# Plain attention: the router's rows spread in two parts of tokens, the second behind the next pass's rows of maxima

### What is the reference?

```python
# L2 attention: 16 heads of 8, no mask
dot = jnp.einsum('bqhs,bkhs->bhqk', queries, keys)
attn = jax.nn.softmax(dot, axis=-1)
out = jnp.einsum('bhqk,bkhs->bqhs', attn, values).reshape(b, t, e)
...
# L2 experts: 16 experts of 64 columns, 4 chosen per token
combine = (jax.nn.one_hot(topk_idx, E, dtype=x.dtype) * topk_weight[..., None]).sum(axis=1)
act = jax.nn.silu(g) * u
expert_out = jnp.einsum('tei,ehi->teh', act, down_proj)
y = jnp.einsum('teh,te->th', expert_out, combine)
...
x = x + s * g
```

### Which lines change?

`Router.spread` gets a range of tokens and a part, and counts its transfers in a semaphore of that part. In the plain attention it is called twice, for 512 tokens each: 32 transfers of 128 KB in place of 16 of 256 KB. Between the two calls the queue waits until the second rows of maxima of all four slots have landed, and then issues the third group's stacks. GpSimd waits for the first part ahead of the first weighing of chunk 0, for the second ahead of that of chunk 1. The other callers of `spread` keep one part.

```diff
-        self.wide_in, self.max_ready = sem("wide_in"), sem("r_max_ready")
+        self.wide_in, self.max_ready = [sem(f"wide_in{c}") for c in range(2)], sem("r_max_ready")
...
-    def spread(self, queue):
+    def spread(self, queue, first=0, size=None, part=0):
 
         n, rows = self.tokens, P // self.per_block
+        size = size or n
         queue.wait_ge(self.rows_out, 16)
         for b in range(self.wide.shape[1]):
             for e in range(self.per_block):
-                src = bass.AP(self.table.tensor, (b * self.per_block + e) * n, [[0, rows], [1, n]])
-                queue.dma_start(self.wide[e * rows:(e + 1) * rows, b, :], src).then_inc(self.wide_in, 16)
+                src = bass.AP(self.table.tensor, (b * self.per_block + e) * n + first, [[0, rows], [1, size]])
+                queue.dma_start(self.wide[e * rows:(e + 1) * rows, b, first:first + size], src
+                                ).then_inc(self.wide_in[part], 16)
...
-    def wait_wide(self, eng):
-        eng.wait_ge(self.wide_in, 16 * self.wide.shape[1] * self.per_block)
+    def wait_wide(self, eng, part=0):
+        eng.wait_ge(self.wide_in[part], 16 * self.wide.shape[1] * self.per_block)
...
-        if j == self.shared:
-            self.router.wait_wide(pool)
+        if r == self.shared:
+            self.router.wait_wide(pool, c)
...
                     stacks.load(sp, 2)
                     if side.early:
                         sp.wait_ge(side.early_ready, side.early)
-                    router.spread(sp)
+                    router.spread(sp, 0, CH, 0)
+
+                    for hh in range(GH):
+                        sp.wait_ge(mrow_in[hh], 32)
                     stacks.load(sp, 3)
+                    router.spread(sp, CH, CH, 1)
```

### Where does the old version spend its time?

How to read it: one execution, slowest core, us unless ns; L and a number is a source line. 1 busy time by engine, 2 the same in 40 slices (tenths; PEclk the granted TensorE clock), 3 DMA queues, 4 the chain that set the end, 5 groups by cost and what they waited for, 6 DMA issues and landing times. The chain is left out here.

```text
span 1183.6 us, 12642 instructions; the slowest of 8 cores (1172.8 to 1183.6 us)
## 1 busy us (share of the span) xinstructions
PE 1030.1 (87%) x4002; PEld 411.9 (35%) x4002; DVE 700.6 (59%) x1203; ACT 520.9 (44%) x895; POOL 284.4 (24%) x421
## 2 busy tenths in 40 slices
PE   7687888888999999999995797999999576899994
PEld 4232222454343444344453221222222142344431
DVE  3778999586343334333335774777785174777723
ACT  5365666513334333433334353566665541144551
POOL 1245676320000000000000622223232010544421
PEclk9887999998998999999997966999998886999997
DMA  5301000212500000000006273000000046700000
GB/s 124 74 0 29 0 1 0 68 59 72 181 1 0 1 1 0 1 1 0 1 1 144 49 147 81 6 5 4 8 5 8 8 143 164 226 1 6 6 6 16
DMA packets 21298, 48.65 MB, mean 41 GB/s; under 512 B 8521, under 2 KB 11402, under 8 KB 19074
## 3 DMA queue, kind: packets, MB, share of 16 engines
q1 hardware_dynamic: 19480, 47.02, 15.7%
q10 hardware_dynamic: 216, 0.66, 0.3%
q0 software_dynamic: 1536, 0.16, 0.1%
HBM read 42.93 MB, written 3.16 MB: 39 GB/s over the span
## 5 line engine op out<-in xcount | busy, mean ns | idle before, releaser
L2535 ACT ACTIVATE a_prob<-a_score 128x512 f32<-128x512 f32 (+3 forms) x384 | 184.7, 547 | 127.4 <-PE a_score L2490 88.5
L1376 DVE TENSOR_TENSOR f_hid<-f_pw,f_sg 128x512 f32<-128x512 f32 x160 | 107.1, 689 | 199.6 <-PE f_pw L1224 100.7
L2580 DVE TENSOR_REDUCE a_mx<-a_ring 128x1 f32<-128x512 f32 x288 | 187.2, 684 | 51.6 <-PE a_ring L2473 50.0
L1317 ACT ACTIVATE f_sg<-f_pg 128x512 f32<-128x512 f32 x162 | 96.2, 597 | 191.4 <-PE f_pg L1264 191.4
L2473 PE MATMUL a_ring<-e_kst,e_qst 72*128 72x512 bf16 x352 | 136.7, 402 | 17.5 <-DMA e_qst<-scratch3q 5.3
L2490 PE MATMUL a_score<-e_qst,e_kst 75*128 75x512 bf16 (+3 forms) x384 | 137.9, 375 | 12.2 <-DMA e_qst<-a_mrow 7.8
L1264 PE MATMUL f_pg<-xn,f_late 128*128 128x512 f32 x216 | 112.3, 602 | 2.9 <-ACT f_sg L1317 2.9
L1233 PE MATMUL f_acc<-f_hid,f_late 128*128 128x512 f32 x216 | 114.2, 612 | 0.0
L1951 POOL MEMSET vst<- 128x2048 f32 x2 | 3.6, 1804 | 417.8 <-POOLq L64 417.8
L2507 PE MATMUL a_acc<-a_prob,vst 128*32 128x512 f32 (+3 forms) x768 | 98.1, 585 | 0.1
L2473 PEld LDWEIGHTS a_ring<-e_kst,e_qst 72*128 72x128 bf16 x352 | 35.3, 101 | 130.7 <-DVE a_mx L2580 62.3
(11 more groups left out here) (371 smaller groups left out, 1455.7 us busy)
## 6 DMA issues: line engine op xcount, KB each, us to landing
e_w<-in_e_w SPq DMA_DIRECT2D x10, 768.0 KB, 18.8
f_late<-in_e_w SPq DMA_DIRECT2D x6, 1152.0 KB, 16.2
wide<-table SPq DMA_DIRECT2D x24, 256.0 KB, 11.3
e_early<-in_e_w SPq DMA_DIRECT2D x3, 1152.0 KB, 10.9
wide<-table SPq DMA_DIRECT2D x16, 128.0 KB
e_qst<-scratch2q SPq DMA_DIRECT2D x9, 192.0 KB
e_kst<-scratch2k SPq DMA_DIRECT2D x27, 64.0 KB
e_kst<-scratch3k SPq DMA_DIRECT2D x27, 64.0 KB
```

What stands on the lines that cost most here:

```text
L1317: act.activation(sg[:, k % BUF, :], pg[:, k % 2, :], ACT.Silu).then_inc(sg_ready, 1)
L1376: dve.tensor_tensor(hid[:, k % BUF, :], pw[:, r % QUAD, :], sg[:, k % BUF, :], ALU.mult).then_inc(hid_ready, 1)
L2535: act.activation(prob[:, g % 2, hh, lows[g]:CH], score[:, n % NSC, 0:CH - lows[g]], ACT.Exp, scale=scale).then_inc(prob_ready, 1)
L2580: dve.tensor_reduce(mx[:, hh, qt, half:half + 1], slot[:, 0:k1 - k0], AX.X, ALU.max).then_inc(ring.emptied, 1)
```

### How fast was the old version?

| | |
|---|---|
| time, median of 3 runs | 1203.48 us (1200.35 to 1227.97) |
| profiled execution, span of the slowest core | 1183.6 us (cores 1172.8 to 1183.6) |
| PE busy | 1030.1 us (87%), x4002 |
| DVE busy | 700.6 us (59%) |
| ACT busy | 520.9 us (44%) |
| POOL busy | 284.4 us (24%) |
| DMA | 48.65 MB, mean 41 GB/s |
| mean granted TensorE clock, slowest core | 0.925 |
| score matmuls waiting on PE, all stages | 12.2 us, of it 7.8 for `e_qst<-a_mrow` |

### Did it help?

Run time went down by 0.87%.

The changed kernel took 1195.54 us (median of 13 runs, 1189.59 to 1260.69) against 1206.35 us (13 runs): ratio 0.9913, 95% interval [0.9893, 0.9934], so 8 to 13 us faster. Medians here hold disturbed executions too, which the ratio leaves out.

A forecast was written before the change was run, and what follows sets the result against it. TensorE was taken to bound the plain attention's score passes, busy 9.87 of 10 us. Waits of 6.2 us plus 4 us of low clock made 10 us, so 1203.5 us became 1193, range 1184 to 1202.

The forecast's parts named there:

- later stages were only to shift: After the plain attention: stages behind it keep their length, so the 10 us saved there count in full.
- The wait, 6.2 us: Second score pass of plain attention: TensorE's waits of 0.74 and 5.43 us for row maxima should go.
- The clock, counted as 4 us: Plain attention behind the waits, until 743: clock at 0.50 costs up to 8.3 us; half counted for other cores.
- That both transfers must be held: Sync queue: holding half the spread (2 MB) and the third group's twelve transfers lets the 713 row land in about 2 us.
- The strongest way to the other side: Third pass: held transfers beside its rows bring back some 6 us of wait with low clock; 1206 us, no own chance.
- That nothing waits for the second part of the weights: Side work of plain attention: held part over near 735, first multiplied near 815, so no wait for it.

### Why was the prediction right, and where its terms were off?

**The main cause.** The plain attention, the stage in which the change acts, works in 8 score passes, and each needs row maxima that come in by transfers of 3 KB. Before, those of the second pass were issued while 6.3 MB of expert weights per token and of queries and keys were still being moved. The last one took 9.6 us to land in the core looked at, and TensorE stood still for the rows, 5.7 us in the mean of the cores. The change holds 2 MB of the weights and 1.15 MB of queries and keys until those rows have landed. The last row then takes 1.8 us, and no core waits. From the issue of the second pass's last row to that of the third pass's it took 40.4 us before and takes 28.8 after, 11.6 less: 5.7 of these are the wait, and 5.2 to 5.9 the low clock that followed it. The whole stage went from 319.3 to 307.0 us in the mean of the cores, and the kernel from 1206.35 to 1195.54 us (ratio 0.9913 [0.9893, 0.9934]). That it is what stands ahead of the rows was shown both ways: with the split in two parts but nothing held, the stage took 320.3 us with waits of 5.8 us; with nothing but the second part held, 306.0 us with 0.2 us.

**The forecast of 1193 us, 10 us less.** It named the wait for the second pass's rows and the low clock behind it, and no other term; later stages were only to shift. Both terms were there and both went, and what follows the stage stayed about as long (239.6 and 240.4 us). The measured gain was 10.8 us by the medians. The forecast started from 1203.48 us, the median of three runs, where thirteen gave 1206.35; the same 10 us taken from that would have given 1196.

**The wait, 6.2 us.** Right for the core it was read from; the mean of the cores was 5.7.

**The clock, counted as 4 us.** This term was sized too small. The forecast took 8.3 us in the profiled core (52 matmuls in 10 us against 31) and halved it for the others, as they kept the low clock for less time. One other core kept it just as long. With 105 idle matmuls put into the wait, which keep the clock at 1.00 and change nothing else, the 40.4 us between the two issues became 35.2: 5.2 us in the mean of the cores are the clock's. That is a lower bound, as in five of the eight cores those matmuls filled the whole wait and may have outlasted it; the 11.6 us less the wait of 5.7 give 5.9. In the core of the forecast the two issues lay 44.1 us apart before and 28.8 after, so 15.3 less, of which 6.2 are waits: 9.1 for the clock where 8.3 were forecast. So wait and clock are worth about the same.

**Why the sum still met the result.** 10 us were forecast, and 11.6 were measured where the change acts: half a microsecond too much for the wait and one to two too little for the clock. That half of one core's figure came this near to the mean of eight was in part luck: it was a guess at the other cores, and not a sum over them. The whole stage gave back 12.3 us and the kernel 10.8. Ahead of the stage, the granted clock is 0.81 in some cores for 100 us and more. In the profiled executions this began the stage at 619.8 us in the mean before and at 630.4 after. The slowest core sets the time, so part of the gain is blurred by it. How much of the difference between stage and kernel this is, and how much the scatter of single profiles, stays open.

**That both transfers must be held.** The forecast credited the gain to holding both. Of the 11.6 us, holding the queries and keys alone gave 9.7, with waits of up to 2.35 us left, and holding the second part of the weights alone gave 11.4. Either takes most of it, and the second part is enough.

**The strongest way to the other side** was that the held transfers would delay the rows of the third pass. They did: in the profiled core those issued at 714.27 and 720.27 took 8.3 and 6.5 us to land. But their pass began only some 20 us later, when the last two had landed in 1.8 and 1.7 us. In the other cores the last but one took up to 5.7 us, and still no core waited for a row.

**That nothing waits for the second part of the weights.** Right: GpSimd never waited for it. The first part is another matter. With all the weights held behind the rows, GpSimd waited 22.9 us for them and TensorE 23.8 us in the core looked at, and the stage took 332.6 us.

### What carries over to other kernels?

Here a transfer of 3 KB on the critical path came as late as 9.6 us after its issue while bulk was still being moved, though the bulk went by another queue. So order bulk loads by when their data is first used, and let what is used late wait for the small ones. Cut a bulk load in two where its first part is needed soon and its second is not. Price a stall of TensorE by the matmuls per 10 us behind it as well as by its length: here 5.7 us of waiting cost 11.6 us.

### What did the runs show of the hardware?

**A small transfer on GpSimd's queue behind bulk on the sync queue.** In the kernel before, the four rows of the second pass took 7.6 to 11.7 us to land in the eight cores, and the last of them 8.6 to 9.7; in core 4 the engines' share was 1.04 from 700 to 710. In the changed kernel the last took 1.7 to 1.8 us in every core; in core 4 the share had fallen to 0.05. With the bulk cut into transfers of 128 KB in place of 256 KB and nothing held, it took 8.3 to 9.9 us. The Trainium skill, "DMA: Bandwidth & Descriptors", section "Queues, rings and completion order", has each DMA engine take turns between the queues that have work for it, packet by packet. Read alone, this would let a small transfer of another queue through quickly; the 9.6 us measured here show that it was not so. The same section says that a completion is written only after all earlier writes of that engine, across its queues. That would agree with a row that lands when the bulk before it does, but no run separates the data's arrival from its completion.

**A short idle time of TensorE has a long tail.** In core 4 of the kernel before, the granted clock behind 5.43 us of idle time was 0.50, its lower level of 1.2 GHz, for 20 us of unbroken matmuls. With only the queries and keys held, 2.35 us were followed by 0.53 in the 10 us around the end of the wait and 0.78 in the 10 after. With 80 idle matmuls in the wait, a rest of 1.89 us was followed by 0.54 in one core, and one of 1.30 us by 1.00 in another.

**A third level of the clock.** In stretches of 50 us of TensorE work without a gap, some cores were granted 0.81 and did 106 matmuls in place of 129. The Trainium skill, "TensorE: Matmul & The Clock Gate", section "Seeing it yourself", names a peak-current limit that takes a die to 13/16 of the clock, 0.8125; the 0.81 here agrees. The same passage has it take the whole die, and here the measurement differs and decides: cores 4 and 6, of one die in one execution, were granted 1.00 and 0.81 from 300 to 400 us of their spans. It fell on some cores and not on others with the transfers in the old order and in the new, so the spans of cores are not to be compared without it.
